# A decoder layer on eight cores: first loads by chunk with context and keys together, cross attention in pairs of units

## The edit

The host lays out `front`: for each of the three chunks the first 376 context columns beside all 512 columns of the key weights, 888 floats a row, and one transfer brings a chunk (before: 376 columns, and two transfers of 256). The second part of the context comes in one transfer, ahead of x. TensorE forms all four key blocks of a chunk in a row, and the first two of the second part go to banks 0 and 1. In cross attention, from the units 6 and 7 on, TensorE makes the scores of two units, the transposes of two units and the outputs of a group in one run each; the queues of VectorE and ScalarE follow. In the tail a few operations change places.

```diff
+        def context(n):
+
+            c, half = n % CC, n // CC
+            return first[:, c, 0:KW] if half == 0 else ctx_raw[:, c, K_HALF[1]]
+
+        def context_landed(n):
+
+            return c_in[min(n, CC)], 16
...
-            ctx_rows = ctx_t.rearrange("(c p) s -> c p s", p=128)
-            def load_context(n):
-                c, half = n % CC, K_HALF[n // CC]
-                sp.dma_start(ctx_raw[:, c, half], ctx_rows[c][:, half]).then_inc(c_in[n], 16)
-
-            def load_key_chunk(n, c):
-                part = slice(c * 256, (c + 1) * 256)
-                sp.dma_start(w_raw[:, SLOT[n], part], w_split[PIECE_AT[n]:PIECE_AT[n + 1]].rearrange("(p m) -> p m", p=128)[:, part]).then_inc(k_in[n][c], 16)
-
             for c in range(CC):
-                load_context(c)
-                load_key_chunk(0, c)
-            for c in range(CC):
-                load_key_chunk(1, c)
+                sp.dma_start(first[:, c, :], front[:, c, :]).then_inc(c_in[c], 16)
+            sp.dma_start(ctx_raw[:, :, K_HALF[1]], ctx_t).then_inc(c_in[CC], 16)
             sp.dma_start(x_in_b[:, :, :], x_rows).then_inc(x_in, 16)
-            for n in range(CC, 2 * CC):
-                load_context(n)
...
-            def k_weight(n, c):
-                part = slice(c * 256, (c + 1) * 256)
-                act.wait_ge(k_in[n][c], 16)
-                act.activation(w_hi[:, SLOT[n], part], w_raw[:, SLOT[n], part], ACT.Copy).then_inc(w_hi_done, 1)
+            def k_weight(c):
+                act.wait_ge(c_in[c], 16)
+                act.activation(w_hi[:, 0:2, c * 256:(c + 1) * 256], first_keys[:, c, :, :], ACT.Copy).then_inc(w_hi_done, 1)
...
-            in_order((c_split, 0), (k_weight, 0, 0), (c_split, 1), (k_weight, 0, 1), (c_split, 2), (k_weight, 0, 2), (k_weight, 1, 0), (k_weight, 1, 1), (k_weight, 1, 2), (k_split, 0), (k_split, 1), (c_split, 3), (c_split, 4), (c_split, 5),
-                     (k_split, 2), (k_split, 3), (w, 2), (k_split, 4), (k_split, 5))
+            in_order((c_split, 0), (k_weight, 0), (c_split, 1), (k_weight, 1), (c_split, 2), (k_weight, 2),
+                     (c_split, 3), (k_split, 0), (k_split, 1), (c_split, 4), (c_split, 5), (k_split, 2), (k_split, 3), (w, 2), (k_split, 4), (k_split, 5))
...
-                     (exp, 3), (exp, 4), (f_sign, 0), (pt_copy, 3), (exp, 5), (o_copy, 0), (exp, 6), (f_sign, 1),
-                     (pt_copy, 5), (exp, 7), (o_copy, 1), (exp, 8), (f_sign, 2), (pt_copy, 7), (exp, 9), (o_copy, 2), (f_sign, 3), (exp, 10), (f_sign, 4),
-                     (pt_copy, 9), (exp, 11), (o_copy, 3), (exp, 12), (pt_copy, 11), (r_copy, 0), (exp, 13), (f_sign, 5),
+                     (exp, 3), (exp, 4), (f_sign, 0), (pt_copy, 3), (exp, 5), (o_copy, 0),
+                     (exp, 6), (exp, 7), (pt_copy, 5), (f_sign, 1), (o_copy, 1), (exp, 8), (exp, 9), (pt_copy, 7), (f_sign, 2), (o_copy, 2),
+                     (exp, 10), (exp, 11), (pt_copy, 9), (f_sign, 3), (o_copy, 3), (exp, 12), (exp, 13), (pt_copy, 11), (r_copy, 0), (f_sign, 4), (f_sign, 5),
                      (pt_copy, 12), (exp, 14), (f_sign, 6), (f_sign, 7), (pt_copy, 13), (o_copy, 5), (exp, 15), (x2_copy, 0), (pt_copy, 14), (pt_copy, 15), (o_copy, 6), (r_copy, 1))
...
             x2_copy(1)
-            gelu(0, 3)
             r_column(1)
             x_quant(1)
             r_row(1)
+            gelu(0, 3)
...
-            def k_weight(n, c):
+            def k_weight(c):
                 part = slice(c * 256, (c + 1) * 256)
-                dve.wait_ge(*k_hi_made(n, c))
-                dve.tensor_tensor(w_lo[:, SLOT[n], part], w_raw[:, SLOT[n], part], raw(w_hi[:, SLOT[n], part]), ALU.subtract).then_inc(w_lo_dve, 1)
+                dve.wait_ge(w_hi_done, c + 1)
+                dve.tensor_tensor(w_lo[:, 0:2, part], first_keys[:, c, :, :], raw(w_hi[:, 0:2, part]), ALU.subtract).then_inc(w_lo_dve, 1)
...
-            in_order((c_split, 0), (k_weight, 0, 0), (c_split, 1), (k_weight, 0, 1), (c_split, 2), (k_weight, 0, 2), (k_weight, 1, 0), (k_weight, 1, 1), (k_weight, 1, 2), (k_split, 0), (k_split, 1))
+            in_order((c_split, 0), (k_weight, 0), (c_split, 1), (k_weight, 1), (c_split, 2), (k_weight, 2),
+                     (c_split, 3), (k_split, 0), (k_split, 1))
 
             dve.wait_ge(x_in, 16)
             for t in range(NT):
                 dve.bn_stats(ln_st[:, t, :], x_in_b[:, t, :]).then_inc(ln_stats, 1)
-                c_split(CC + t)
+                c_split(CC + 1 + t)
             for t in range(NT):
                 dve.wait_ge(ln_stats, t + 1)
                 dve.sem_inc(held_dve, 1)
                 dve.bn_aggr(ln_mv[:, t, :], ln_st[:, t, :]).then_inc(ln_var, 1)
-            in_order((c_split, 5), (k_split, 2), (k_split, 3))
+            in_order((k_split, 2), (k_split, 3))
...
-            for u in range(3, 12):
-                row_max(u + 2)
-                pt_copy(u)
-                if u == 3:
-                    f_mean(1)
-                if u == 9:
+            row_max(5)
+            pt_copy(3)
+            f_mean(1)
+            for g in range(3, 7):
+                row_max(2 * g)
+                pt_copy(2 * g - 2, (0,))
+                row_max(2 * g + 1)
+                pt_copy(2 * g - 2, (1,))
+                if g == 5:
                     sums_inverse(0)
+                pt_copy(2 * g - 1)
             on_norm(0)
             on_last(0)
             row_max(14)
...
-                     (x_inverse, 1), (x_round, 1), (x_gain, 1), (hidden_max, 0, 0), (hidden_max, 0, 1), (hidden_max, 0, 2), (r_low, 1), (hidden_max, 0, 3))
+                     (x_inverse, 1), (x_round, 1), (x_gain, 1), (hidden_max, 0, 0), (hidden_max, 0, 1), (r_low, 1), (hidden_max, 0, 2), (hidden_max, 0, 3))
...
             for c in range(CC):
                 pe.wait_ge(c_lo_done, c + 1)
-                pe.wait_ge(*k_lo_made(0, c))
-                key_products(0, c)
-                key_products(1, c)
-            for c in range(CC):
-                pe.wait_ge(*k_lo_made(1, c))
-                key_products(2, c)
-                key_products(3, c)
+                pe.wait_ge(w_lo_dve, c + 1)
+                for u in range(4):
+                    key_products(u, c)
             for c in range(CC):
                 pe.wait_ge(c_lo_done, CC + c + 1)
                 for u in (4, 5):
-                    if c == 0:
-                        pe.wait_ge(k_lo_done, u - 3)
                     key_products(u, c)
...
             cross_scores(4)
             transposes(2)
             cross_outputs(0, 0)
-            for u in range(3, 12):
-                cross_scores(u + 2)
-                transposes(u)
-                if u == 3:
-                    pe.wait_ge(*pt_copied(2, 1))
-                    weight_sums(1)
-                if u == 11:
+            cross_scores(5)
+            transposes(3)
+            pe.wait_ge(*pt_copied(2, 1))
+            weight_sums(1)
+            cross_outputs(0, 1)
+            for g in range(3, 7):
+                cross_scores(2 * g)
+                cross_scores(2 * g + 1)
+                transposes(2 * g - 2)
+                transposes(2 * g - 1)
+                if g == 6:
                     turned_sums(0)
-                cross_outputs((u - 2) // 2, u % 2)
+                cross_outputs(g - 2, 0)
+                cross_outputs(g - 2, 1)
             cross_scores(14)
...
```

More of the change, by code:

```diff
@@ L31 @@
 HID = 2048
+KW = 376
 HC = HID // 128
@@ L74, in mm3, with build @@
     return pe.matmul(out, l_lo, r_hi, start=False, stop=stop)
-def build(nc, x, ctx_t, w_split, w_ffn, decay, bo, b1, b2, gamma, beta, ident, xpos, bits, out):
+def build(nc, x, front, ctx_t, w_split, w_ffn, decay, bo, b1, b2, gamma, beta, ident, xpos, bits, out):
     pw_scr = nc.dram_tensor("pw_scr", (H, T + TT), F32, kind="Internal").ap()
@@ L151, in build @@
                     [("v_c", [ST, NST, D], F32), ("q_s", [128, KC, 2, T], F32R), ("q_z", [128, KC, 2, T], F32R)],
+                    [("pad_tab", [128, 4 * KC * T], F32), ("first", [128, CC, KW + D], F32)],
                     [("tab", [128, 4, KC, T], F32), ("qk_raw", [128, 2, 2 * T], F32), ("qk_sin", [128, 2, 2 * T], F32),
@@ L154, in build @@
         hq, v_c, q_s, q_z = rv["hq"], rv["v_c"], rv["q_s"], rv["q_z"]
-        tab, qk_raw, qk_sin, qk_cos = (rv[n] for n in ("tab", "qk_raw", "qk_sin", "qk_cos"))
+        tab, qk_raw, qk_sin, qk_cos, first = (rv[n] for n in ("tab", "qk_raw", "qk_sin", "qk_cos", "first"))
+        first_keys = first[:, :, KW:KW + D].rearrange("p c (n m) -> p c n m", n=2)
         ra = region(39232,
@@ L205, in build @@
         tab_in = [sem("tab_in_q"), sem("tab_in_k")]
-        c_in = [sem(f"c_in{n}") for n in range(2 * CC)]
+        c_in = [sem(f"c_in{n}") for n in range(CC + 1)]
         w_in = [sem(f"w_in{s}") for s in range(SLOTS + 2)]
-        W_LANDED = [16 * (ROUND[n] + 1) for n in range(len(PIECES))]
-        k_in = [[sem(f"k_in{n}{c}") for c in range(CC - 1)] + [w_in[SLOT[n]]] for n in range(2)]
```

(36 more changed lines are left out.)

## The program it belongs to

```python
def reference(x, ctx_768, ...):      # x (8, 224, 512), ctx_768 (8, 750, 384), float32
    x = x + retention(layernorm(x))            # q, k, v, xPos, 8 heads with decay, gated output, projection
    x = x + cross_attention(layernorm(x), ctx_768)
    x = x + ffn(x)                             # layernorm, 8 bit activations, ternary weights, hidden 2048
    return x

def cross_attention(x, context, Wq, Wk, Wv, Wo, bo):   # 8 heads of 64
    q, k, v = x @ Wq, context @ Wk, context @ Wv       # split in heads
    sim = einsum('bihd,bjhd->bhij', q, k) * 64 ** -0.5
    out = einsum('bhij,bjhd->bihd', softmax(sim), v)
    return out.reshape(B, 224, 512) @ Wo + bo
```

## Where the time went without the edit

| | |
|---|---|
| time, median of 3 runs | 169.85 us (169.76 to 170.34) |
| time of the profiled execution | 169.38 us |
| its span, slowest core | 167.5 us (cores 166.4 to 167.5) |
| busy: TensorE, VectorE, ScalarE, GpSimd | 159.9, 113.4, 114.4, 68.0 us |
| chain of waits, share by engine | PE 88%, DMA 4%, DVE 3% |
| one float32r matmul of 376 columns in the chain | 0.17 us |
| VectorE: row maximum 112x750, x16 | 14.9 us, 937 ns each |
| ScalarE: exponential 112x750, x16 | 14.2 us, 886 ns each |
| VectorE: copy of a half of transposes, x23 | 10.9 us, 497 ns each |
| VectorE busy, 12 to 32 us (sum of windows) | 19.0 us of 20 |
| granted TensorE clock | 1.0, all cores 0.996 or more |

### One profiled run, no edit

One profiled execution on the slowest core, in us unless ns is written; L12 is line 12 of the kernel. 1 busy time (PEld: TensorE's weight loads), 2 busy tenths in 40 slices (PEclk: granted clock), 3 DMA queues, 4 the chain that ended last, 5 costly groups with the idle time before them and its releaser, 6 DMA issues.

```text
span 167.5 us, 3082 instructions; the slowest of 8 cores (166.4 to 167.5 us)
## 1 busy us (share of the span) xinstructions
PE 159.9 (95%) x1115; PEld 131.0 (78%) x1116; DVE 113.4 (68%) x240; ACT 114.4 (68%) x203; POOL 68.0 (41%) x73
## 2 busy tenths in 40 slices
PE   7779999999999999999999999999999999989991
PEld 7669999977899998787789978888884774637660
DVE  0469899999834699876452678777871780898931
ACT  4277486185366769799935796779778376899930
POOL 3822505954179660600030679915022116128400
PEclk9999999999999999999999999999999999999999
DMA  5899979999999999998669918998990001200003
GB/s 93 213 262 346 327 277 255 322 257 224 283 278 306 320 286 370 332 324 296 206 210 290 329 55 274 261 311 193 311 304 30 0 4 32 93 0 0 4 9 101
DMA packets 11711, 35.12 MB, mean 210 GB/s; under 512 B 1848, under 2 KB 3520, under 8 KB 11584
## 3 DMA queue, kind: packets, MB, share of 16 engines
q1 hardware_dynamic: 11664, 34.93, 69.4%
q10 hardware_dynamic: 32, 0.00, 0.0%
HBM read 34.43 MB, written 0.47 MB: 208 GB/s over the span
## 4 chain that ended last, share of the span: by engine, by line
PE 88%; DMA 4%; DVE 3%; SPq 1%; ACT 1%; issue 1%; DVEq 0%
PE psum L72 14%; PE psum L73 13%; PE psum L74 13%; PE psum L1370 7%; PE psum L1357 7%; PE psum L1336 4%; PE psum L1314 4%; PE psum L1481 4%; DMA w_raw<-in_w_split 4%; PE psum L1395 4%; PE psum L1340 3%; PE psum L1225 2%; PE psum L1462 2%; PE psum L1474 2%; PE psum L1215 2%; PE psum L1387 1%
## 5 line engine op out<-in xcount | busy, mean ns | idle before, releaser
L630 ACT ACTIVATE w_hi<-w_raw 128x1024 fp32r<-128x1024 f32 (+1 forms) x18 | 18.4, 1036 | 8.2 <-DMA w_raw<-in_w_split 8.1
L824 DVE TENSOR_TENSOR w_lo<-w_raw,w_hi 128x1024 fp32r<-128x1024 f32 x16 | 22.1, 1394 | 1.0 <-ACT w_hi L630 1.0
L960 DVE TENSOR_REDUCE small<-psum 112x1 f32<-112x750 f32 x16 | 14.9, 937 | 7.7 <-PE psum L1340 7.7
L726 ACT ACTIVATE prob<-psum,small 112x750 f32<-112x750 f32 x16 | 14.2, 886 | 6.5 <-DVE small L960 6.4
L568 POOL TENSOR_SCALAR f_raw<-f_raw,wq_inv 128x1024 f32<-128x1024 f32 x12 | 13.3, 1123 | 12.5 <-DVE o_f L994 5.2
L72 PE MATMUL psum<-xt_hi,w_hi 128*128 128x224 f32 x64 | 17.8, 279 | 0.0
L73 PE MATMUL psum<-xt_lo,w_hi 128*128 128x224 f32 x64 | 17.6, 275 | 0.0
L74 PE MATMUL psum<-xt_hi,w_lo 128*128 128x224 f32 x64 | 17.5, 274 | 0.0
L681 ACT ACTIVATE f_raw<-f_raw 128x1024 f32<-128x1024 f32 x16 | 16.7, 1047 | 0.0
L685 ACT ACTIVATE w_q<-f_raw,magic 128x1024 bf16<-128x1024 f32 x12 | 13.6, 1145 | 0.0
L1357 PE MATMUL psum<-idn,prob 112*125 112x112 f32 x96 | 13.2, 273 | 0.1
(11 more groups left out here) (177 smaller groups left out, 426.4 us busy)
## 6 DMA issues: line engine op xcount, KB each, us to landing
f_raw<-in_w_ffn SPq DMA_DIRECT2D x28, 512.0 KB, 8.8
w_raw<-in_w_split SPq DMA_DIRECT2D x19, 512.0 KB, 8.4
w_raw<-in_w_ffn SPq DMA_DIRECT2D x4, 512.0 KB, 8.0
tab<-in_xpos SPq DMA_DIRECT2D x2, 896.0 KB, 10.5
dmat<-pw_scr SPq DMA_DIRECT2D x1, 1127.0 KB, 10.2
wq_f<-in_w_split SPq DMA_DIRECT2D x2, 512.0 KB, 12.3
w_raw<-in_w_split SPq DMA_DIRECT2D x6, 128.0 KB, 6.3
ctx_raw<-in_ctx_t SPq DMA_DIRECT2D x3, 188.0 KB, 4.7
```

The costliest lines, as they stand in the source:

```text
L630: act.activation(flat(w_hi, n), flat(w_raw, n), ACT.Copy).then_inc(w_hi_done, 1)
L726: act.activation(prob[:, u % PROB_SLOTS, :], score_row(u), ACT.Exp, bias=negmax[:, t, h:h + 1], accum_out=rsum[:, t, h:h + 1]).then_inc(ex ...
L824: dve.tensor_tensor(flat(w_lo, n), flat(w_raw, n), raw(flat(w_hi, n)), ALU.subtract).then_inc(w_lo_dve, 1)
L960: dve.tensor_reduce(negmax[:, t, h:h + 1], score_row(u), AX.X, ALU.max, negate=True).then_inc(max_done, 1)
```

## Expected

The prediction took the kernel as bound by TensorE, busy 159.9 of 167.5 us. Its sum was 169.85 - 1.8 (front) - 1.3 (cross attention pairs) = 166.8, stated as 167.1 us for VectorE's possible share, range 165.8 to 168.9.

## Measured

The edit cost 1.6% of the run time.

The changed kernel takes 172.75 us (median of 6 executions, 171.93 to 174.94) against 170.01 us for the kernel before in the same series (169.58 to 170.46). The ratio is 1.0156, 95% interval 1.0122 to 1.0191; single executions in which some cores ran visibly longer at a lower clock count as slow (here the one of 174.94 us) and stand in the medians, but not in the ratios. The profiled execution took 172.55 us; its slowest core, core 1, spans 170.8 us, 3.3 us more than the slowest core of before.

What follows compares the result with a forecast made beforehand.

Steps and rivals of the forecast that it cites:

- The pairs fit in 4.15 us, and each of four saves 0.32: Cross attention: a pair of units in one run saves 0.18 on scores and 0.14 on outputs, 1.3 us for four pairs.
- tight: Cross attention pairs: all fits in a period of 4.15 us; only the fourth transpose half is close against its bank's copy.
- The front: 2.7 us of waits vanish, the start is 0.9 later, 1.8 net: Key products at the front: 2.7 us lost waiting for chunks should vanish, first chunk 0.9 us later, net 1.8 us less.
- A chunk was to land every 1.3 to 1.9 us: Front: at 238 to 342 GB/s a 455 KB chunk lands faster than TensorE's 2.06 us of matmuls for each chunk.
- The guess that VectorE would take a part of the front's gain: VectorE, nearly full from 12 to 32 us, may take some of the front's gain: 167.1 us said instead of 166.8.
- The tail orders count as nothing: Tail: the operations that change places there were given no gain or loss in the sum.
- The forecast's way to slower: Cross attention: VectorE's and ScalarE's pair-order queues cost 0.7 us a pair, 2.8 in all, front's gain lost: 172.3 us; slower 0.09.

## Looking back

### Why the prediction was wrong

I forecast 167.1 us, 165.8 to 168.9, faster with a chance of 0.82. The kernel takes 172.75 us, 1.56% more than the kernel before. The main cause is one dependency at the last pair of cross attention, which the prediction did not look at: TensorE stands still for 1.6 us ahead of the transposes of unit 11, and on half of the cores (24 of 48 in six executions) its clock falls to the lower level behind that and costs 1.5 us more. The kernel of before with the pairs alone, front and tail untouched, already took 1.0142 of its time. With only the banks and the copy order of that last pair amended in the changed kernel, the ratio fell from 1.0156 to 1.0046. The rest, 0.5%, is the front.

**The pairs fit in 4.15 us, and each of four saves 0.32.** This step failed twice.

- The last pair is not like the others. Up to unit 10 the halves of the transposes go round three banks (the pieces of memory that TensorE writes to); the two of unit 11 were fixed to banks 4 and 6, because bank 7 takes the turned sums. Bank 4 had just been filled by the second half of unit 10. In the order by units there were scores and outputs between the two, and no wait; in pairs they are neighbours. The copy that frees the bank stood behind the row maximum of unit 13 in VectorE's queue: 0.93 us of maximum, 0.43 of copy until TensorE could go on. I had worked out one pair in the middle and multiplied by four.
- In the three regular pairs I called the fourth transpose half "tight" and charged nothing. The saving itself is there: a pair's scores take 1.55 instead of 1.74 us and its outputs 1.30 instead of 1.45. But twelve transposes take 1.50 us where two blocks of six took 0.64 each, so about 0.2 us of it is given back. In the trace of the kernel with the amended last pair a copy of the first half ends at 113.41 us, and the last three weight loads of the twelve start at 113.46. That this copy is what they wait for is read from one pair, not tested. A pair saves 0.13, and the kernel of before with the pairs, their last one amended, ran at 0.9993 (0.9970 to 1.0016) of its time.

**The clock.** No term stood for it, since it was 1.00 throughout before. With the wait kept but filled with nine useless matmuls the clock stayed up on every core (its mean was under 0.993 in none of 32 cases of one core in one execution), and the ratio was 1.0103 instead of 1.0156. The Trainium skill (TensorE: Matmul & The Clock Gate, "Part 1: The HAM clock gate") says that by default this gate is throttled and that activity releases it, with two levels, 1.2 and 2.4 GHz. The trace agrees on the levels: windows of 0.5 us inside the fall show 0.50, those outside 1.00, and longer ones across its edges lie between (0.55 and 0.60).

**The front: 2.7 us of waits vanish, the start is 0.9 later, 1.8 net.** Measured, in one profiled execution each: the first scores come 0.5 us later on the slowest cores and 1.0 later by the medians of the eight (92.2 before, 93.2 after). The times say the same: the new front and tail with the old cross attention ran at 1.0065, and with the amended pairs at 1.0046 where the old front with the same pairs ran at 0.9993. That is 0.5 to 0.65%, 0.9 to 1.1 us, with an uncertainty of about 0.4% to each side. The later start was right, 0.9 us by the medians (5.9 and 6.8). The waits did not vanish: TensorE's gaps between the first key product and the first products of x are 1.2 us after, as before, by the medians. Three parts were mis-sized.

- The waits were read from core 4, which had the worst front of the eight before: 2.2 us of gaps, where the others had 0.2 to 1.6. The 2.7 itself took every matmul at 0.17 us, and so counted 0.5 us of slower matmuls as waiting. The time is set by the slowest core, but not by the same one after a change.
- A chunk was to land every 1.3 to 1.9 us, with the whole bandwidth for itself. It took 4.7 us from the first to the third (median; 4.4 and 4.5 in two other profiles with this front), 2.2 to 2.4 each, above TensorE's 2.06. With the following transfers held back it was 3.5, 1.8 each and so inside the range forecast: those behind cost those ahead. The Trainium skill (DMA: Bandwidth & Descriptors, "Queues, rings and completion order") says that each DMA engine takes descriptors in the order of its ring, but that a later one may finish its write before an earlier one; no run here shows the order in which writes finished.
- I looked at the chunks alone. The second context part, now one transfer ahead of x, moved the statistics of x from 12.99 to 14.29 us on the slowest cores, and the first products of x then waited 0.57 us for VectorE's low part. All cores show this wait after (0.54 to 0.57 us) and none before; that the later statistics cause it is read from the order of the work, not tested.

The guess that VectorE would take a part of the front's gain named the right engine for that last wait, but there was no gain to take. **The tail orders count as nothing** was right: from the scores of unit 15 to the end 36.83 us pass before, and 36.85 with the new tail and the old cross attention.

The forecast's way to slower, 0.7 us in each of four pairs from the queues of VectorE and ScalarE, had VectorE's queue right and the place wrong: it was one wait at one pair, and TensorE's clock. That its 172.3 us lies near the measured 172.75 is luck.

### What to carry to other kernels

When a steady pattern is regrouped, walk through its last round with the buffer numbers written out: the exceptions of a tuned kernel (a bank borrowed for something else) sit there, and what kept them free of waits was the order that is being changed. A wait on TensorE is to be counted with its clock behind it: here 1.6 us of standing still came to 3.1 on half of the cores, and the slowest core sets the time. And read the gaps that a change is to remove on all cores before they go into the sum, not on the slowest alone.

### What the runs showed of the hardware

- A single stand of 1.6 us in a stream in which TensorE was otherwise busy brought the granted clock to the lower level on half of the cores, and not on the rest. Why on these is open: counted from a core's own start, the wait ended at 122.52 us on a core with the fall, and at 122.45 and 123.65 us on two without. Transposes stand on both sides of the wait, and no run shows whether they have a part in it. The fall came after the wait was over: on core 1 at or after 124 us, with TensorE busy again since 123.07. With a wait of 0.4 us in its place the mean clock stayed at 0.993 or more in 78 of 80 cases of one core in one execution. In the profile with the loads behind the chunks held back, the six cores whose longest wait in the front was 1.4 to 3.9 us show the lower level behind it, and the two with 0.7 us do not.
- Nine needless matmuls in the wait kept the clock up in 32 of 32 such cases, and gave back 0.5% of the whole kernel by the ratios, 1.0103 (1.0063 to 1.0142) against 1.0156 (1.0122 to 1.0191).
- Landing times are not set by a transfer's own size alone: three chunks of 444 KB (in units of 1,024 bytes, the 455 KB of the forecast) took 4.4 to 4.7 us from the first to the third in three profiles with the other loads queued behind them, and 3.5 us with those held back.
